# Last stage reordered, its transfers on SyncE, real projections first, and the cosine clamp on GpSimd

**Trace summary.** How to read it: one execution, slowest core, us unless ns; L and a number is a source line. 1 busy time by engine, 2 the same in 40 slices (tenths; PEclk the granted TensorE clock), 3 DMA queues, 4 the chain that set the end, 5 groups by cost and what they waited for, 6 DMA issues and landing times.

```text
span 3062.1 us, 38456 instructions
## 1 busy us (share of the span) xinstructions
PE 2964.0 (97%) x14480; PEld 2499.3 (82%) x14480; DVE 1646.4 (54%) x1984; ACT 1169.0 (38%) x1530; POOL 296.7 (10%) x353
## 2 busy tenths in 40 slices
PE   8999999999999999999999999999999999999697
PEld 7888888888888888888788788889989888787576
DVE  4346353432336535333276656746756636896993
ACT  3235222532224432442132222345445524454584
POOL 4000000000000000001110000023223210000000
PEclk9999999999999999999999999989999999999898
DMA  4223244464322234445754323264554476666311
GB/s 168 96 89 103 96 143 145 132 199 144 103 96 97 96 104 150 144 145 185 190 172 147 75 56 91 54 166 128 154 155 129 136 235 227 206 213 220 124 39 14
DMA packets 257955, 410.92 MB, mean 134 GB/s; under 512 B 19632, under 2 KB 183760, under 8 KB 256672
## 3 DMA queue, kind: packets, MB, share of 16 engines
q1 hardware_dynamic: 221088, 291.03, 31.0%
q0 software_dynamic: 34384, 117.89, 11.6%
q10 hardware_dynamic: 2352, 0.17, 0.1%
HBM read 314.64 MB, written 94.38 MB: 134 GB/s over the span
## 4 chain that ended last, share of the span: by engine, by line
PE 92%; DVE 3%; issue 2%; DMA 1%; ACT 1%; SPq 1%; POOL 0%; DVEq 0%; ACTq 0%; POOLq 0%
PE acc L412 24%; PE acc L413 24%; PE acc L414 24%; PE stat L412 6%; PE stat L413 5%; PE stat L414 5%; PE stat L619 3%; SPq L538 0%; PE stat L917 0%; DVE sq L2048 0%; DMA raw<-in_late_units 0%; DMA pre<-in_x_units 0%; DMA ri<-ri_scr 0%; DMA x_part<-top_scr 0%; PE stat L1402 0%
## 5 line engine op out<-in xcount | busy, mean ns | idle before, releaser
L168 DVE TENSOR_TENSOR ws<-raw,ws 128x1024 fp32r<-128x1024 f32 x270 | 319.9, 1222 | 737.2 <-ACT ws L163 737.0
L163 ACT CAST ws<-raw 128x1024 fp32r<-128x1024 f32 x272 | 273.9, 1052 | 816.0 <-PE acc L414 755.5
L412 PE MATMUL acc<-x,ws 128*128 128x512 f32 x1152 | 450.1, 391 | 9.4 <-DVE x L318 9.4
L413 PE MATMUL acc<-x,ws 128*128 128x512 f32 x1152 | 449.0, 390 | 0.0
L414 PE MATMUL acc<-x,ws 128*128 128x512 f32 x1152 | 448.9, 390 | 0.0
L412 PE MATMUL acc<-h,ws 128*128 128x512 f32 x1024 | 399.4, 390 | 0.0
L414 PE MATMUL acc<-h,ws 128*128 128x512 f32 x1024 | 398.5, 389 | 0.0
L413 PE MATMUL acc<-h,ws 128*128 128x512 f32 x1024 | 398.5, 389 | 0.0
L412 PEld LDWEIGHTS acc<-x,ws 128*128 128x128 f32 x1152 | 216.7, 188 | 55.2 <-issue 9.3
L413 PEld LDWEIGHTS acc<-x,ws 128*128 128x128 f32 x1152 | 216.8, 188 | 45.3 <-issue 0.5
L414 PEld LDWEIGHTS acc<-x,ws 128*128 128x128 f32 x1152 | 216.7, 188 | 45.0
(11 more groups left out here) (195 smaller groups left out, 5145.2 us busy)
## 6 DMA issues: line engine op xcount, KB each, us to landing
raw<-in_w_units SPq DMA_DIRECT2D x272, 512.0 KB, 4.2
h<-s_scr SPq DMA_DIRECT2D x256, 256.0 KB, 5.1
s_scr<-tmp POOLq DMA_DIRECT2D x128, 256.0 KB, 4.0
h<-a_scr SPq DMA_DIRECT2D x64, 512.0 KB, 7.0
a_scr<-raw POOLq DMA_DIRECT2D x48, 512.0 KB, 4.9
raw<-in_late_units SPq DMA_DIRECT2D x43, 512.0 KB, 5.5
ri_scr<-stage POOLq DMA_DIRECT2D x32, 512.0 KB, 7.5
ri<-ri_scr POOLq DMA_DIRECT2D x16, 1024.0 KB, 6.9
```

The source lines that it names most:

```text
L163: nc.scalar.copy(dst[0], m.raw[:, k, :]).then_inc(s.hi_done, 1)
L168: nc.vector.tensor_tensor(dst[1], m.raw[:, k, :], dst[0].bitcast(F32), ALU.subtract).then_inc(s.lo_done, 1)
L412: nc.tensor.matmul(out, stationary[0], moving[0], start=start, stop=False)
L413: nc.tensor.matmul(out, stationary[0], moving[1], start=False, stop=False)
```

**Starting point.**

| what | value |
|---|---|
| time, median of 3 runs | 3069.22 us (3067.66 to 3069.73) |
| profiled execution, its own time | 3063.93 us |
| its span | 3062.1 us |
| mean granted TensorE clock | 0.984 of full speed |
| TensorE busy | 2964.0 us (97%) |
| VectorE busy | 1646.4 us (54%) |
| ScalarE busy | 1169.0 us (38%) |
| GpSimd busy | 296.7 us (10%) |

**Task.**

```python
# sr, si: [B, 4, 512], two encoders of x
qr = heads(sr @ Wq_r.T + bq_r); kr = heads(sr @ Wk_r.T + bk_r)
qi = heads(si @ Wq_i.T + bq_i); ki = heads(si @ Wk_i.T + bk_i)
...  # complex scores, softmax over the 4 tokens, weighted values, output projection: attn_r, attn_i
R = einsum('bnd,ned->bne', attn_r, int_Wr) - einsum('bnd,ned->bne', attn_i, int_Wi)
I = einsum('bnd,ned->bne', attn_r, int_Wi) + einsum('bnd,ned->bne', attn_i, int_Wr)
phase = arctan2(Ii * Rj - Ri * Ij, Ri * Rj + Ii * Ij)      # for each pair i, j of the 4 tokens
f = cos(phase) * strength[..., None]
sup_r = einsum('bijd,bjd->bd', f, R); sup_i = einsum('bijd,bjd->bd', f, I)
norm = sqrt(sum(sup_r ** 2 + sup_i ** 2, -1) + 1e-8)
mr = (sup_r @ meas_Mr.T - sup_i @ meas_Mi.T) / norm
mi = (sup_r @ meas_Mi.T + sup_i @ meas_Mr.T) / norm
out = gelu(layernorm(sqrt(mr ** 2 + mi ** 2) @ post_W.T + post_b))
h = relu(concat([out, x]) @ W_top1 + b_top1)
y = relu(h @ W_top2 + b_top2) @ W_top3
```

**Change tried.** The order of the calls in the last stage is another on TensorE, ScalarE and VectorE. The stores to `ri_scr` and the loads of `ri` move from GpSimd's queue to SyncE's, in between the weight and row loads. The clamp of the cosines moves from VectorE to GpSimd. The target of the last weight unit (`top2`) and that of `h1_t` change places in `h`, and the cut of that unit waits for 30 interference tiles instead of 32. In the scores stage both real projections come first, and TensorE's calls there are written out instead of looped. The long lists of calls are cut below to the parts near the end of the interference tiles.

```diff
--- before.py
+++ after.py
@@ -124,6 +124,9 @@
         do(b, b % 4)
 
 
+REAL_FIRST = (0, 2, 1, 3)
+
+
 def encoder_loads(nc, sp, io, m, s):
 
     def pair(q, src, first):
...
-                pair(pair_of(half, job, 4 + n, n), io.x_units, X_UNITS * (half + 1) + 2 * n)
+                pair(pair_of(half, job, 4 + n, n), io.x_units,
+                     X_UNITS * (half + 1) + 2 * (n if half + 1 < HALVES else REAL_FIRST[n]))
                 if n < 3:
...
 
 QK_BUFS = 2
 QR, QI, KI, KR, NKI = range(5)
-MATRICES = [(0, QR, "q_r"), (1, QI, "q_i"), (2, KR, "k_r"), (3, KI, "k_i")]
+MATRICES = [(0, QR, "q_r"), (1, KR, "k_r"), (2, QI, "q_i"), (3, KI, "k_i")]
 PAIRS = HEADS // 2
 STEPS_Q = TILES * PAIRS
 GROUPS = 4
...
         for mat, slot, _ in MATRICES:
-            if j == 0 and mat < 2:
-                loaded = (s.r_tile_loaded, s.i_tile_loaded)[mat]
+            if j == 0 and mat % 2 == 0:
+                loaded = (s.r_tile_loaded, s.i_tile_loaded)[mat // 2]
                 pe.wait_ge(loaded[buf], i * (8 * TILE_DMAS) + 8 * TILE_DMAS)
...
                 st = [m.x[:, part, bass.ds(mat * C * D + c * D + j * P, P)] for part in range(2)]
-                mv = [view[:, mat % 2, part, c, :] for part in range(2)]
+                mv = [view[:, mat // 2, part, c, :] for part in range(2)]
                 last = product(nc, m.acc[:, mat, :], st, mv, c == 0, c == C - 1)
...
 
-    rolled(pe, STEPS_Q // 8, 8, step, 1)
+    for n in range(STEPS_Q):
+        step(*divmod(n, 8), n + 1 < STEPS_Q)
...
 
+    def load(y):
+
+        x, b = divmod(y, 2)
+        if b == 0:
+            sp.wait_ge(s.ri_stored[x % 2], 16 * N * (x // 2 + 1))
+        if y >= 2:
+            sp.wait_ge(s.fz_done, y - 1)
+        src = io.ri_scr[x].rearrange("p n (k d) -> p (n k) d", k=2)[:, :, bass.ts(b, W)]
+        sp.dma_start(m.ri[:, b, :].rearrange("p (a d) -> p a d", d=W), src).then_inc(s.ri_loaded[b], 16)
+
+    def store(k):
+        step, tk = divmod(k, 2)
+        q, n = step // N, N_OF[step]
+        sp.wait_ge(s.r_done, k + 1)
+        sp.wait_ge(s.i_out, k + 1)
+        sp.dma_start(io.ri_scr[2 * q + tk, :, n, :], m.stage[:, k % 2, :]).then_inc(s.ri_stored[k % 2], 16)
...
     load_unit(stream_place(1) + 0, 1)
     load_unit(stream_place(1) + 1, 0)
+    store(0)
     load_unit(stream_place(1) + 1, 1)
     load_unit(stream_place(2) + 0, 0)
+    load_unit(stream_place(2) + 0, 1)
     load_quarter(2)
-    load_unit(stream_place(2) + 0, 1)
+    store(1)
     load_unit(stream_place(2) + 1, 0)
     load_unit(stream_place(2) + 1, 1)
+    store(2)
...
     load_unit(stream_place(15) + 0, 0)
+    load_unit(stream_place(15) + 0, 1)
     load_quarter(15)
-    load_unit(stream_place(15) + 0, 1)
+    store(27)
+    load(10)
     load_unit(stream_place(15) + 1, 0)
     load_unit(stream_place(15) + 1, 1)
+    store(28)
     load_unit(M_AT, 0)
     load_split(0)
     load_split(1)
+    store(29)
+    load(11)
     load_rows()
+    store(30)
     load_split(2)
     load_split(3)
+    store(31)
+    load(12)
+    load(13)
+    load(14)
+    load(15)
...
@@ -1502,8 +1572,8 @@
     interfere(9, 1)
     interfere(10, 0)
     interfere(10, 1)
+    turn(2)
     interfere(11, 0)
-    turn(2)
     interfere(11, 1)
     interfere(12, 0)
...
@@ -1596,7 +1666,7 @@
         cut_hi(nc, act, m, s, raw_uses(stream_place(step) + mat), matrix_slot(m, slot_of(step) + mat, k), k)
 
     def last_cut():
-        act.wait_ge(s.i_done, I_TILES)
+        act.wait_ge(s.i_done, I_TILES - 2)
         cut_hi(nc, act, m, s, raw_uses(M_AT), [m.top2[:, part, :] for part in range(2)], 0)
...
-    late_cut(15, 1, 1)
+    last_terms(9)
     take_imag(29)
-    guess(10)
     last_cut()
-    first_terms(9)
-    last_terms(9)
+    norm(4)
     take_product(30)
     take_imag(30)
-    norm(4)
+    sup_hi(4)
+    squares(11)
     take_product(31)
     take_imag(31)
...
@@ -2054,9 +2124,6 @@
         prod = products(m, y)
         dve.wait_ge(s.pair_mul, 3 * y + 3)
         nc.vector.tensor_tensor(prod[:, :, 0, :], prod[:, :, 0, :], prod[:, :, 1, :], ALU.add).then_inc(s.pair_sum, 1)
-        dve.wait_ge(s.pair_sum, y + 1)
-
-        nc.vector.tensor_scalar(prod[:, :, 0, :], prod[:, :, 0, :], 1.0, -1.0, ALU.min, ALU.max).then_inc(s.cos_done, 1)
 
     def second_terms(y):
...
+    cosines(9)
+    directions(10)
     late_cut(15, 1, 0)
-    pairs(9)
-    directions(10)
-    take(29)
     late_cut(15, 1, 1)
-    cosines(9)
-    last_cut()
     invert(10)
     second_terms(9)
-    invert_norm(3)
+    take(29)
     add_terms(9)
-    take(30)
     weigh(9)
+    last_cut()
     add_up(9)
     units(10)
+    take(30)
+    pairs(10)
+    sup_lo(4)
+    cosines(10)
     invert_norm(4)
-    pairs(10)
+    directions(11)
     take(31)
-    cosines(10)
-    sup_lo(4)
-    directions(11)
...
 
 
 def final_pool(nc, pool, io, m, s):
-    def store(k):
-        step, tk = divmod(k, 2)
-        q, n = step // N, N_OF[step]
-        pool.wait_ge(s.r_done, k + 1)
-        pool.wait_ge(s.i_out, k + 1)
-        pool.dma_start(io.ri_scr[2 * q + tk, :, n, :], m.stage[:, k % 2, :]).then_inc(s.ri_stored[k % 2], 16)
-
-    def load(y):
-
-        x, b = divmod(y, 2)
-        if b == 0:
-            pool.wait_ge(s.ri_stored[x % 2], 16 * N * (x // 2 + 1))
-        if y >= 2:
-            pool.wait_ge(s.fz_done, y - 1)
-        src = io.ri_scr[x].rearrange("p n (k d) -> p (n k) d", k=2)[:, :, bass.ts(b, W)]
-        pool.dma_start(m.ri[:, b, :].rearrange("p (a d) -> p a d", d=W), src).then_inc(s.ri_loaded[b], 16)
+    def clamp(y):
+
+        prod = products(m, y)
+        pool.wait_ge(s.pair_sum, y + 1)
+        nc.gpsimd.tensor_scalar(prod[:, :, 0, :], prod[:, :, 0, :], 1.0, -1.0, ALU.min, ALU.max).then_inc(s.cos_done, 1)
 
     def load_x_part(x):
...
-    store(10)
-    store(11)
-    store(12)
...
+    clamp(1)
+    clamp(2)
+    clamp(3)
+    clamp(4)
+    clamp(5)
+    clamp(6)
+    clamp(7)
+    clamp(8)
+    clamp(9)
+    clamp(10)
+    clamp(11)
+    clamp(12)
     load_x_part(1)
-    load(15)
...
+    clamp(14)
     load_x_part(2)
     load_x_part(3)
+    clamp(15)
     load_x_part(4)
     load_x_part(5)
     load_x_part(6)
@@ -2771,10 +2795,10 @@
...
 
-    m.h1_t = m.h[:, 0, 2048:3072].rearrange("p (b w) -> p b w", b=2)
+    m.h1_t = m.h[:, 0, 6144:7168].rearrange("p (b w) -> p b w", b=2)
     m.amp_t = m.h[:, 0, 4096:5120].rearrange("p (b w) -> p b w", b=2)
     m.z_t = m.h[:, 0, 5120:6144].rearrange("p (b w) -> p b w", b=2)
-    m.top2 = m.h[:, 0, 6144:8192].rearrange("p (b w) -> p b w", b=2)
+    m.top2 = m.h[:, 0, 2048:4096].rearrange("p (b w) -> p b w", b=2)
```

More of the change, by code:

```diff
@@ L1325, in final_sync @@
     load_quarter(3)
+    store(3)
     load_unit(stream_place(3) + 1, 0)
     load_unit(stream_place(3) + 1, 1)
+    store(4)
     load_unit(stream_place(6) + 0, 0)
@@ L1330, in final_sync @@
     load_quarter(4)
+    store(5)
+    store(6)
+    load(0)
+    load(1)
     load_quarter(5)
+    store(7)
+    store(8)
     load_quarter(6)
+    store(9)
     load_unit(stream_place(6) + 1, 0)
+    load(2)
     load_unit(stream_place(6) + 1, 1)
+    store(10)
     load_unit(stream_place(7) + 0, 0)
@@ L1337, in final_sync @@
     load_quarter(7)
+    store(11)
     load_unit(stream_place(7) + 1, 0)
     load_unit(stream_place(7) + 1, 1)
+    load(3)
+    store(12)
     load_unit(stream_place(10) + 0, 0)
@@ L1342, in final_sync @@
     load_quarter(8)
+    store(13)
+    store(14)
+    load(4)
     load_quarter(9)
+    store(15)
+    store(16)
+    load(5)
     load_quarter(10)
+    store(17)
     load_unit(stream_place(10) + 1, 0)
     load_unit(stream_place(10) + 1, 1)
+    store(18)
+    load(6)
     load_unit(stream_place(11) + 0, 0)
@@ L1349, in final_sync @@
     load_quarter(11)
+    store(19)
     load_unit(stream_place(11) + 1, 0)
     load_unit(stream_place(11) + 1, 1)
+    store(20)
+    load(7)
     load_unit(stream_place(14) + 0, 0)
@@ L1354, in final_sync @@
     load_unit(stream_place(14) + 0, 1)
+    store(21)
+    store(22)
     load_quarter(13)
+    load(8)
+    store(23)
+    store(24)
     load_quarter(14)
+    load(9)
+    store(25)
     load_unit(stream_place(14) + 1, 0)
     load_unit(stream_place(14) + 1, 1)
+    store(26)
     load_unit(stream_place(15) + 0, 0)
+    load_unit(stream_place(15) + 0, 1)
     load_quarter(15)
-    load_unit(stream_place(15) + 0, 1)
+    store(27)
+    load(10)
     load_unit(stream_place(15) + 1, 0)
     load_unit(stream_place(15) + 1, 1)
+    store(28)
     load_unit(M_AT, 0)
@@ L1515, in final_tensor @@
     interfere(15, 0)
+    turn(4)
     interfere(15, 1)
-    turn(4)
     measure(0, (0, 1))
@@ L1520, in final_tensor @@
     measure(1, (0, 1))
+    turn_amp(0)
     measure(1, (2,))
-    turn_amp(0)
     post(0)
@@ L1526, in final_tensor @@
     measure(2, (2,))
+    turn_amp(1)
     measure(3, (0, 1))
-    turn_amp(1)
     turn_z(0)
+    post(1)
     measure(3, (2,))
-    post(1)
     top(0)
+    turn_amp(2)
     measure(4, (0, 1))
+    post(2)
+    measure(4, (2,))
+    turn_z(1)
```

(456 more changed lines are left out.)

57 lines of the change are left out of this document (23 added, 34 removed).

**Effect.** The edit saved 1.4% of the run time.

| what | before | changed |
|---|---|---|
| time, median of 4 runs each | 3068.44 us | 3025.33 us (3024.62 to 3026.50) |
| ratio of the times | | 0.986, 95% interval 0.9843 to 0.9877 |
| span of the profiled execution | 3062.1 us | 3023.9 us |
| start of the last stage (first tile taken by VectorE) | 2476.2 us | 2476.8 us |
| last stage, from there to the end | 585.9 us | 547.1 us |

The change is 43.1 us faster. The two profiled executions start the last stage within 0.7 us of each other, so the whole difference of their spans, 38.2 us, lies in that stage: it is 585.9 - 547.1 = 38.8 us shorter. The execution of the kernel before that was profiled took 3063.93 us, less than the median of 3068.44 us, hence 38 us here and 43 us in the medians.

A forecast was written before the change was run, and what follows sets the result against it. The prediction took VectorE as the bound from 2852.6 us until the last turn. It summed 16.5 (stall) + 4.5 (clamp) - 2 (latency) + 2.5 (real projections) to about 22 us, forecasting 3047 us, between 3033 and 3061.

The forecast's parts named there:

- The new order only hides the clamp, and the moved transfers are worth nothing: Last stage: new order fills the clamp's latency hole with inverting and reduction work, 2 us taken back; moved transfers get no term.
- The stall behind the last cut is worth 15 to 18 us: VectorE idles 17.88 us until 2832.60, awaiting the last weight unit's rounded half; starting its cut two tiles earlier gains 15 to 18.
- The 31.41 us gap on GpSimd ahead of a piece's load is no slow queue: GpSimd's queue before a piece's load: the weighting that frees the buffer starts only at 2839.73, behind VectorE's stall.
- The clamp gives back 4 to 5 us, less 2 us for its latency: VectorE's sixteen clamps of 0.96 us, some five in the saturated stretch: 4 to 5 us gained, 2 us back for GpSimd latency.
- Real projections first hide 2.5 us: TensorE's 7.6 us wait on the scratch rows: one more product, 12 matmuls at 0.21 us, hides 2.5 us of it.
- The tail stays: After the last turn: about 65 us, with its 2.9 us wait on the last partial rows, unchanged since queue and buffer stay.
- The other side, named with 3080 us: stores block SyncE's queue, and the clamp's latency shows: SyncE stores block weight and split loads; 3 us of clamp exposed in eleven pieces, 33 us, gives 3080 us; slower: chance 0.05.

**Why the prediction was right in direction and too small by half.**

The prediction was 3047 us, 22 us of gain; the change took 3025.33 us, 43.1 us less than the 3068.44 us of before, and below the range of 3033 to 3061 us. Two things are the main causes of the outcome, and the sum had only one of them: the early cut, 18.8 us alone. The other, 17.0 us on top of it, is the new order of the calls on TensorE, ScalarE and VectorE in the last stage, together with five loads that stand one store earlier in their queue's list. These are loads of pieces, the sixteen blocks of interference results that are read back from HBM.

Put on one after the other, the parts measured this. The early cut of the last weight unit alone took the kernel to 3047.37 us, 18.8 us faster than before. With the new engine orders added (and the real projections first) it took 3045.02 us, 21.2 us faster, which is level with the cut alone within the intervals. With the five loads also one store earlier, transfers still on GpSimd's queue and the clamp still on VectorE, it took 3030.36 us, 35.8 us faster. So orders and earlier loads, which the sum had at nothing, are worth 17.0 us on top of the cut, most of the 21 us that the forecast missed. The move to SyncE's queue then added 0.8 us, which is nothing that shows, and the clamp on GpSimd some 6 us. The other way round, the whole change without the early cut still keeps 34.7 us, and the whole change without its new engine orders keeps nothing: 3066.99 us. The new orders thus brought no gain that shows without the earlier loads. The earlier loads without the new orders were run only together with SyncE's queue and the clamp on GpSimd.

Step by step:

- **The new order only hides the clamp, and the moved transfers are worth nothing.** This was the step that failed. The prediction read VectorE as the bound from 2852.6 us on, where it is nearly full, and gave the new order no other job than to fill the hole behind the clamp. It looked at GpSimd's list for a slow queue and not for loads that stand behind a store. What was missed lies before 2850 us. From 2550 to 2850 us VectorE had 300 - 246.03 = 54 us of idle time in the kernel before: the stall of 17.9 us, and 34.6 us of waits for interference tiles. In that stretch VectorE was busy 258.84 us with the early cut alone, 259.62 us with the new orders added, and 271.39 us with the earlier loads as well. So 12.8 us of the 25 us belong to the cut and 12.6 us to orders and loads together. That head start is paid back behind 2850 us: there TensorE's idle time is 195.20 - 158.28 = 36.9 us with the cut alone and 178.50 - 154.17 = 24.3 us with orders and loads. The rows are the kernel before, the cut alone, the cut with the new orders, and that with the earlier loads (stretch, length, then busy times of TensorE, its weight load, VectorE, ScalarE and GpSimd, granted clock, DMA share, GB/s):

```profile
2550.00:2850.00 300.00, 274.66 (x1202) 226.17 (x1201) 246.03 (x245) 143.23 (x209) 22.93 (x35) 0.96 0.66 226
```

```profile
2550.00:2850.00 300.00, 286.85 (x1268) 236.28 (x1266) 258.84 (x258) 152.29 (x222) 25.33 (x38) 0.99 0.69 234
```

```profile
2550.00:2850.00 300.00, 281.54 (x1220) 230.47 (x1218) 259.62 (x259) 146.54 (x218) 24.17 (x37) 0.97 0.66 228
```

```profile
2550.00:2850.00 300.00, 284.19 (x1258) 234.26 (x1257) 271.39 (x270) 156.83 (x229) 24.22 (x36) 0.98 0.67 231
```

Behind 2850 us, the cut alone and then the cut with orders and loads:

```profile
2850.00:3045.20 195.20, 158.28 (x808) 132.55 (x808) 143.68 (x209) 120.44 (x194) 7.95 (x10) 0.95 0.15 34
```

```profile
2850.00:3028.50 178.50, 154.17 (x779) 128.54 (x777) 129.85 (x197) 113.98 (x188) 7.94 (x10) 0.96 0.12 29
```

- **The stall behind the last cut is worth 15 to 18 us.** Right in mechanism, and nearly in size where it stands alone: cutting the last weight unit two tiles earlier gave 18.8 us in the old order. Taken out of the whole change, the same step costs 8.4 us by the medians, with single runs of that kernel spread from 3025 to 3037 us and the intervals overlapping. The sum added it as if it did not depend on the order; these two numbers speak against that.
- **The 31.41 us gap on GpSimd ahead of a piece's load is no slow queue.** Right. With the new places of the loads kept and the clamp on VectorE, GpSimd's queue gave 3030.36 us and SyncE's 3029.62 us.
- **The clamp gives back 4 to 5 us, less 2 us for its latency.** Near in size: with the clamp on VectorE the change keeps 36.6 of 43.1 us, some 6 us less, though the intervals overlap. The reason for taking something back was another. The clamp lasts 1.47 to 3.52 us on GpSimd, less than the 4 us estimated, but VectorE operations beside it stretch, one from 1.22 to 2.37 us, and 15.4 us of clamps freed only 8.2 us of VectorE; stretched operations account for 6.8 of the missing 7.2 us. The Trainium skill, page "SBUF — State Buffer", section "SBUF: two separate sides", says that VectorE and GpSimd share a pair of ports as an exclusive lock, for VectorE operations with two SBUF inputs too when GpSimd's operation reads SBUF. By that, the trace agrees: the stretched operation has two SBUF inputs and ends 1.08 us after the clamp, about its own length.
- **Real projections first hide 2.5 us.** Missed: the traces show no gain, though no run took this part out alone. TensorE reached the wait later by one product, as foreseen, but the imaginary rows also landed later: it resumed at 1511.60 us instead of 1508.99 us, after a wait of 7.3 us instead of 7.2 us. A second wait of 2.7 us for `qk` followed, since VectorE's first cut there waits for a table (`select`) and began at 1520.73 us instead of 1518.70 us. The written-out calls removed one pause of 3.6 us at 1750 us; together the last stage starts 0.7 us later.
- **The tail stays.** Nearly: from the start of the last norm to the end it went from 3062.1 - 2995.8 = 66.3 us to 3023.9 - 2961.5 = 62.4 us, mainly through the 2.9 us wait for the last partial rows, which is gone. That norm itself came 34.3 us earlier, which is most of the gain.
- **The other side, named with 3080 us: stores block SyncE's queue, and the clamp's latency shows.** It did not come, and the part of it that is real came at another place. With the old engine orders the change lost all its gain (3066.99 us). There ScalarE's wait for late weights from 2550 to 2850 us rose from 8.3 to 33.6 us, as SyncE's queue stood at the loads of pieces for 78.3 us instead of the 26.9 us of the changed kernel; its waits at the stores did not grow. The prediction did not see that the new orders are what avoids it.
- **A term left out: what follows a pause.** Idle time was priced at its own length. In the last stage TensorE's idle time fell by 28.0 us, and its busy time by another 10.8 us for the same matmuls, with the mean granted clock up from 0.95 to 0.98. That is over a quarter of that stage's 38.8 us; how much of it is the clock alone was not taken apart.

**What to carry to other kernels.**

When several engines run fixed lists, price a new order by the idle time of the engine that feeds the bottleneck over the whole stage, not by the stretch where it is already full; here 54 us of VectorE idle time stood open in the 300 us before the saturated end. In a queue that works in order, a load that is free to go must not stand behind a store that waits for a later tile: five loads moved by one place were worth 14.7 us once the engines' orders fitted them, and changing the queue under them nothing. Gains of an order and of a removed stall need not add up: the early cut measured 18.8 us put into the old order and about 8 us taken out of the new one.

**What the runs showed of the hardware that was not expected.**

- A GpSimd clamp of 128x1536 fp32 took between 1.47 and 3.52 us, and it stretched VectorE operations of 128x1024 that ran beside it from 1.22 to as much as 2.45 us. VectorE had clamped the same data in 0.96 us.
- The queue on GpSimd and that on SyncE moved the same stores and loads equally well here: 3030.36 and 3029.62 us.
- In the kernel before, TensorE resumes slowly behind its long waits. This is its timeline after the wait of 13.74 us for a norm, and below it the busy times of two stretches of it, with the granted clock of 0.50 and then 1.00 (the third number from the end):

```profile
2845.23 1.97 PE L1402 MATMUL stat<-table,sup 128*128 128x128 f32 x8 [13.74 <-ACT stat L1647]
...
2847.42 0.63 PE L413 MATMUL acc<-x,h 128*128 128x512 f32 x1
2847.85 0.63 PE L414 MATMUL acc<-x,h 128*128 128x512 f32 x1
...
2849.30 0.40 PE L412 MATMUL acc<-x,h 128*128 128x512 f32 x1
2849.54 0.40 PE L413 MATMUL acc<-x,h 128*128 128x512 f32 x1
```

```profile
2845.20:2849.00 3.80, 3.77 (x13) 3.39 (x14) 3.77 (x5) 2.11 (x4) 0.00 (x0) 0.50 0.97 348
2849.30:2852.60 3.30, 3.30 (x16) 2.71 (x15) 3.27 (x5) 0.02 (x1) 0.53 (x1) 1.00 0.95 340
```

The same matmuls start 0.43 us apart at first and 0.24 us apart from 2849.30 us on: that is the 1.2 GHz level of the granted clock (0.50) and then the 2.4 GHz level (1.00). Over 2500 to 2800 us of the changed kernel, where TensorE is busy 297.80 of 300.00 us, the granted clock is 1.00.
